# Segment attention in a six-layer decoder: from one batch per step to two batches and half of the heads per step, with the projections as three fp32r products

## The edit

A step is now a pair of batches times half of the heads, so there are still eight. A chunk product has 512 columns (both batches), and there are eight chunks and four v products in a step. Weights and activations are split into a high and a low part in fp32r, and each product becomes three fp32r products accumulated in the same bank. Per step three of the eight final adds of the rotary step run on DVE instead of POOL. The output accumulates over the two half-head steps in one bank and is added to `x` once per pair. The weights come in six pieces, each split as it arrives; the transposition of `x` is spread over the start; buffers are lent from `q_stack` and `k_stack`, so the zeroing of `q_stack` moves from DVE at the program's start to POOL at the layer's end.

```diff
-                dve.memset(q_stack[32:64].bitcast(F32), 0.0)
-                dve.memset(q_stack[64:128].bitcast(F32), 0.0)
...
+    PAIR = 2
     STEPS = BATCHES
+    COLS = PAIR * SEQ
+    PT = COLS // 128
+    PS = COLS // SEG
...
+    C = A_CHUNKS // 2
+    H = HEADS // 2
+    PIECE = 512
...
+    units = [(bt, par) for bt in range(PT) for par in range(2)]
...
+    NCH = 2 * C
+    chunk_list = [(which, c) for c in range(C) for which in "qk"]
+    NV = PT
+    DVE_ADDS = (1, 3, 5)
     products = [("chunk", 1, c) for c in range(NCH)] + [("v", 1, n) for n in range(NV)]
-    in_slot = (2, 2, 2, 2, 2, 2, 2, 2)
...
+    in_slot = (2, 1, 2, 1, 2, 1, 1, 1)
...
+        body, at = [("xs", 1, 0)] if g == 1 else [], 0
+        for u in range(NU):
+            mine, at = products[at:at + in_slot[u]], at + in_slot[u]
+            body.append(("scores", 0, u + 2) if u + 2 < NU else ("scores", 1, u + 2 - NU))
+            if u in (3, 5, 7):
+                body.append(("heads", 0, (u - 3) // 2))
+            body += mine[:1]
+            body.append(("norm", 0, u + 1) if u + 1 < NU else ("norm", 1, 0))
+            body.append(("probsT", 0, u))
+            body += mine[1:]
+            if u in (4, 6):
+                body.append(("out", 0, (u - 4) // 2))
+            if u in (2, 4, 6):
+                body.append(("pv", 0, u // 2 - 1))
+        body += [products[at], ("pv", 0, 3), ("out", 0, 2), ("heads", 0, 3), ("out", 0, 3)]
+        if g == 1:
+            body.append(("add", 0, 0))
+        assert at + 1 == len(products)
+        return body
+
+    bodies = [body_of(g) for g in range(2)]
+    first = [("xT", 0, 0), ("xs", 0, 0)] + [("chunk", 0, c) for c in range(NCH)]
+    first += [("xT", 0, 1), ("xT", 0, 2), ("xT", 0, 3), ("scores", 0, 0), ("v", 0, 0), ("scores", 0, 1), ("v", 0, 1), ("norm", 0, 0)]
+    first += [("v", 0, n) for n in range(2, NV)] + [("rest", 0, 0)]
...
+        lent = chip["q_stack"][:].bitcast(F32).rearrange("p a b c -> p (a b c)")
+        w_raw, xT = lent[:, 0:NW], lent[:, NW:NW + TILES * 128]
+        w_part = [sb(f"w_{p}", [128, NW], F32R) for p in ("high", "low")]
+        xs = [sb(f"xs_{p}", [128, COLS], F32R) for p in ("high", "low")]
...
+        k_lent = chip["k_stack"][:].bitcast(F32).rearrange("p a b c -> p (a b c)")
+        swapped = [k_lent[:, PS * H * A_DK + COLS * r:PS * H * A_DK + COLS * (r + 1)] for r in range(RING)]
+        own_term = sb("term", [128, RING // 2, COLS])
+        terms = [lent[:, NW + TILES * 128 + COLS * r:NW + TILES * 128 + COLS * (r + 1)] for r in range(RING // 2)]
+        term = terms + [own_term[:, r, :] for r in range(RING // 2)]
...
+                for i, at in enumerate(PIECES):
+                    sp.dma_start(w_raw[:, at:at + PIECE], a["L0_attn_W_qkv"][:, at:at + PIECE]).then_inc(w_in[i], 16)
...
+                def low(i):
+                    at = PIECES[i]
+                    pool.wait_ge(w_high, i + 1)
+                    pool.tensor_tensor(w_part[1][:, at:at + PIECE], w_raw[:, at:at + PIECE], w_part[0][:, at:at + PIECE],
+                                       ALU.subtract).then_inc(pool_w_low, 1)
...
-                        pool.tensor_tensor(swapped[:, r, :], swapped[:, r, :], chip["seg_sin"], ALU.mult).then_inc(sin_ready, 1)
-                        pool.wait_ge(sin_ready, after(s, NCH, n + 1))
-                        pool.tensor_tensor(dst, term[:, r, :].rearrange("p (s t) -> p s t", t=SEG),
-                                           swapped[:, r, :].rearrange("p (s t) -> p s t", t=SEG), ALU.add).then_inc(term_used, 1)
+                        pool.tensor_tensor(by_batch(swapped[r]), by_batch(swapped[r]), cos_sin("seg_sin"), ALU.mult)\
+                            .then_inc(sin_ready, 1)
+                        if n not in DVE_ADDS:
+                            pool.wait_ge(sin_ready, after(s, NCH, n + 1))
+                            if n == 0 and (s[0] is not None or s[1] >= 2):
+                                pool.wait_ge(scores_free, after((s[0], s[1] - 2), NU, NU + 2))
+                            pool.tensor_tensor(rotated(g, n), by_segment(term[r]), by_segment(swapped[r]), ALU.add)\
+                                .then_inc(term_used, 1)
+                        if n == 1 and at_start(s):
+                            low(2)
+                    elif what == "rest":
+                        low(4)
+                        low(5)
...
                 pool.wait_ge(pv_full, (STEPS - 1) * NP)
-                pool.wait_ge(term_used, STEPS * NCH)
-                for i, (lo, hi) in enumerate(((32, 64), (64, 128))):
+                pool.wait_ge(term_used, STEPS * (NCH - DVE_SHARE))
+                for i in range(2):
+                    pool.wait_ge(proj_full[i], STEPS * NPROJ)
+                filled = 0
+                for stack, value in (("k_stack", TWO_MINUS_ONES), ("q_stack", 0.0)):
+                    for lo, hi in ((32, 64), (64, 128)):
+                        pool.memset(chip[stack][lo:hi].bitcast(F32), value).then_inc(stacks_filled, 1)
+                        filled += 1
...
+                def high(i):
+                    at = PIECES[i]
+                    act.wait_ge(w_in[i], 16)
+                    act.activation(w_part[0][:, at:at + PIECE], w_raw[:, at:at + PIECE], ACT.Copy,
+                                   scale=A_DK ** -0.5 if i % 3 == 0 else 1.0).then_inc(w_high, 1)
...
+                    elif what == "xs":
+                        if at_start(s):
+                            act.wait_ge(xT_ready, 1)
+                        else:
+                            for i in range(2):
+                                act.wait_ge(proj_full[i], after((s[0], s[1] - 1), NPROJ, NPROJ))
+                        at = of_pair(s, COLS, 0)
+                        act.activation(xs[0][:], xT[:, at:at + COLS] if s[0] is None else xT[:, bass.ds(at, COLS)],
+                                       ACT.Copy).then_inc(xs_high, 1)
+                        if at_start(s):
+                            for i in range(2, 6):
+                                high(i)
...
+                def add_late(s, n):
+
+                    g, r = s[1] % 2, n % RING
+                    dve.wait_ge(sin_ready, after(s, NCH, n + 1))
+                    dve.tensor_tensor(rotated(g, n), by_segment(term[r]), by_segment(swapped[r]), ALU.add)\
+                       .then_inc(dve_term_used, 1)
...
+                    elif what == "xs":
+                        at = of_pair(s, COLS, 0)
+                        dve.wait_ge(xs_high, of_pair(s, 1, 1))
+                        dve.tensor_tensor(xs[1][:], xT[:, at:at + COLS] if s[0] is None else xT[:, bass.ds(at, COLS)],
+                                          xs[0][:], ALU.subtract).then_inc(xs_low, 1)
+                        if at_start(s):
+                            low(0)
+                            low(1)
...
-                        dve.tensor_tensor(term[:, r, :], bank, chip["seg_cos"], ALU.mult)
-                        dve.stream_shuffle(swapped[:, r, :], bank, [i ^ 1 for i in range(32)]).then_inc(proj_free[m % 2], 1)
+                        dve.tensor_tensor(by_batch(term[r]), by_batch(bank), cos_sin("seg_cos"), ALU.mult)
+                        dve.stream_shuffle(swapped[r], bank, [i ^ 1 for i in range(32)]).then_inc(proj_free[m % 2], 1)
+                        if n - 1 in DVE_ADDS:
+                            add_late(s, n - 1)
...
+                    elif what == "add":
+                        dve.wait_ge(y_full, after(s, PT, PT + PT))
+                        at = of_pair(s, PT, 0)
+                        rows = x[:, at:at + PT, :] if s[0] is None else x[:, bass.ds(at, PT), :]
+                        dve.tensor_tensor(rows, rows, y[:].rearrange("p (t d) -> p t d", d=D), ALU.add).then_inc(y_free, 1)
...
+                product = ((0, 0), (0, 1), (1, 0))
...
-                pe.wait_ge(wq_scaled, 1)
-                pe.wait_ge(memory_ready, 1)
-                pe.wait_ge(pmv_in, 16 * 2 * GS)
-                pe.wait_ge(xT_ready, 4)
...
+                    elif what == "xs":
+                        if at_start(s):
+                            pe.wait_ge(memory_ready, 1)
+                        pe.wait_ge(xs_low, of_pair(s, 1, 1))
                     elif what in ("v", "chunk"):
                         m = PROJ[what, n]
+                        if n == 0 and (g == 1 or at_start(s)):
+                            pe.wait_ge(w_low, 2 + g)
+                            if g == 1 or what == "v":
+                                pe.wait_ge(pool_w_low, 1 + 2 * g)
                         pe.wait_ge(proj_free[m % 2], after(s, NPROJ, m // 2 + 1))
                         if what == "v":
-                            t, at = n // 2, 2 * HEADS * A_DK + 512 * (n % 2)
-                            ins = mm(proj[m % 2][:], xs[:, b, 128 * t:128 * t + 128], w_qkv[:, at:at + 512], start=True, stop=True)
+                            at = 2 * HEADS * A_DK + PIECE * g
```

(118 more changed lines are left out.)

105 lines of the change are left out of this document (45 added, 60 removed).

## What the kernel has to compute

```python
x = x + _L0_attn_ref(_layernorm(x, axis=-1), g_norm, W_qkv, W_out, pm)
...
x = seq * rsqrt(mean(seq * seq) + eps) * g_norm
q, k, v = split(x @ W_qkv, 3)                       # W_qkv: 128 x 3072, 16 heads of 64
q = q * cos + _rotate_half(q) * sin                 # rotary, pairs of neighbouring rows
k = k * cos + _rotate_half(k) * sin
# folded into segments of 64 tokens; 16 memory keys and values (pm) before each segment's own
scores = einsum('bhid,bhjd->bhij', q, k) * dh ** -0.5
attn = softmax(where(mask, scores, NEG_INF))
out = einsum('bhij,bhjd->bhid', attn, v)
return out @ W_out                                  # W_out: 1024 x 128
```

## The kernel as it stood

| what | value |
| --- | --- |
| time before, median of 3 (lowest to highest) | 1332.78 us (1329.97 to 1334.55) |
| the profiled execution's own time, and its span | 1331.63 us, 1329.8 us |
| span, 60 to 340 us: where the segment layer's steps lie | granted clock 0.69 at 60:80, 0.81 at 80:120, 1.00 from 120 to 340 |
| busy in the 160 us from 120 to 280, instructions that touch the scores banks | PE 40.10 us in 680 instructions (a step has 136: 8 units of 17) |
| the same, instructions that touch the projection banks | PE 71.71 us, DVE 61.33 us, ACT 23.74 us |
| busy from 200 to 240 us | PE 39.35, DVE 28.49, ACT 26.80, POOL 31.11 us |
| DVE per unit, means in 60:280: maximum, reciprocal, normalisation | 482, 161, 739 ns |
| DVE clears q_stack ahead of everything, two memsets | 5178 ns each |
| POOL fills k_stack at the end of the layer, two memsets | 5210 and 5219 ns |

### One profiled run, no edit

One profiled execution on the slowest core, in us unless ns is written; L12 is line 12 of the kernel. 1 busy time (PEld: TensorE's weight loads), 2 busy tenths in 40 slices (PEclk: granted clock), 3 DMA queues, 4 the chain that ended last, 5 costly groups with the idle time before them and its releaser, 6 DMA issues. The chain is left out here.

```text
span 1329.8 us, 26469 instructions
## 1 busy us (share of the span) xinstructions
PE 1076.0 (81%) x9145; PEld 723.4 (54%) x9145; DVE 858.8 (65%) x2545; ACT 673.3 (51%) x1608; POOL 484.4 (36%) x632
## 2 busy tenths in 40 slices
PE   2379999999549999844999999379898899992783
PEld 2247677677425665523666666246565566661342
DVE  7646666665258787366666666388887666636565
ACT  1136666667215555535788787135554555551221
POOL 0256777778045242032211112444444443401000
PEclk9969999999769999966999999579999999995967
DMA  3500000000143231031000000433453323400001
GB/s 104 81 1 2 2 0 0 0 0 2 35 46 47 30 50 27 2 92 35 1 0 0 0 0 1 73 48 49 48 61 39 53 41 40 50 3 1 0 0 32
DMA packets 65147, 36.43 MB, mean 27 GB/s; under 512 B 31073, under 2 KB 59672, under 8 KB 64920
## 3 DMA queue, kind: packets, MB, share of 16 engines
q1 hardware_dynamic: 56912, 25.03, 10.9%
q0 software_dynamic: 6912, 9.52, 6.6%
q10 hardware_dynamic: 1224, 0.59, 0.2%
HBM read 12.43 MB, written 1.05 MB: 10 GB/s over the span
## 5 line engine op out<-in xcount | busy, mean ns | idle before, releaser
L1049 ACT ACTIVATE self_probs<-self_scores_exp 128x512 f32<-128x512 f32 x192 | 113.7, 596 | 99.1 <-PE self_scores_exp L1267 92.1
L1120 DVE TENSOR_REDUCE self_peak<-self_scores_max 128x2 f32<-128x512 f32 (+1 forms) x192 | 130.7, 686 | 35.3 <-PE self_scores_max L1240 33.9
L1620 DVE TENSOR_TENSOR moe_h_low<-moe_h,moe_h_high 128x512 fp32r<-128x512 f32 x128 | 88.1, 688 | 75.3 <-ACT moe_h_high L1608 74.8
L510 POOL TENSOR_TENSOR seg_swapped<-seg_swapped,table 128x256 f32<-128x256 f32 x128 | 99.3, 776 | 69.8 <-DVE seg_swapped L616 69.7
L558 ACT ACTIVATE seg_probs<-seg_scores,seg_neg_peak 128x80 f32<-128x80 f32 x256 | 80.4, 327 | 85.1 <-DVE seg_neg_peak L619 85.1
L1124 DVE CUSTOM_DVE_ANT_0 cross_unused<-cross_scores_max,mask_q 128x256 bf16<-128x256 f32 x256 | 93.5, 419 | 21.2 <-PE cross_scores_max L1240 21.0
L1605 ACT ACTIVATE moe_h<-moe_h,b 128x512 f32<-128x512 f32 x128 | 84.7, 662 | 37.5 <-PE moe_h L1652 32.4
L1049 ACT ACTIVATE cross_probs<-cross_scores_exp 128x512 f32<-128x512 f32 x128 | 73.9, 596 | 58.0 <-PE cross_scores_exp L1259 57.2
L664 PE MATMUL seg_proj<-seg_xs,seg_w_qkv 128*128 128x256 f32 x256 | 92.6, 451 | 6.8 <-ACT seg_xs L542 5.7
L1597 POOL TENSOR_TENSOR moe_acc<-moe_scaled,moe_acc 128x512 f32<-128x512 f32 x28 | 36.0, 1287 | 144.3 <-DVE moe_scaled L1630 144.3
L1608 ACT ACTIVATE moe_h_high<-moe_h 128x512 fp32r<-128x512 f32 x128 | 76.7, 599 | 4.2
(11 more groups left out here) (399 smaller groups left out, 2797.8 us busy)
## 6 DMA issues: line engine op xcount, KB each, us to landing
moe_raw<-in_L_ffn_W SPq DMA_DIRECT2D x16, 256.0 KB, 3.1
q_stack<-cross_part SPq DMA_DIRECT2D x48, 64.0 KB
k_stack<-cross_part POOLq DMA_DIRECT2D x48, 64.0 KB, 4.9
self_stages<-self_part SPq DMA_DIRECT2D x48, 64.0 KB
self_stages<-self_part POOLq DMA_DIRECT2D x48, 64.0 KB, 5.0
q_stack<-self_part SPq DMA_DIRECT2D x48, 64.0 KB
k_stack<-self_part POOLq DMA_DIRECT2D x48, 64.0 KB, 4.9
self_yT<-self_oT SPq DMA_DIRECT2D x128, 8.0 KB
```

What stands on the lines that cost most here:

```text
L510: pool.tensor_tensor(swapped[:, r, :], swapped[:, r, :], chip["seg_sin"], ALU.mult).then_inc(sin_ready, 1)
L1049: act.activation(probs[:, unit % RING, :], p2[unit % BANKS][:], ACT.Exp, scale=w["scale"]).then_inc(exp_done, 1)
L1120: dve.reduce_max(peak[:, b, qh, h:h + nh], p1[n % 2][:].rearrange("p (h k) -> p h k", h=nh), AX.X)\
L1620: dve.tensor_tensor(h_part[1][:, s % RING, :], h_ps[s % RING][:], h_part[0][:, s % RING, :], ALU.subtract).then_inc(h_low, 1)
```

## Expected

It took TensorE to bound the segment layer's steps, VectorE and GpSimd close behind. From 1333 us: 28 less for the steps, 4 more for split waits, 2 less at the start, 1 more for memsets: 1308 us, range 1288 to 1326.

## Timing with the edit

Run time went up by 5.9%.

| | before | after |
| --- | --- | --- |
| median (executions) | 1332.19 us (4) | 1408.07 us (4) |
| lowest to highest | 1329.97 to 1334.55 us | 1406.18 to 1412.58 us |
| span of the profiled execution | 1329.8 us | 1404.8 us |

The kernel is slower: ratio 1.0586, 95% interval 1.0561 to 1.0611. That is 76 us, where about 25 us less were forecast.

What follows compares the result with a forecast made beforehand.

Steps and rivals of the forecast that it cites:

- TensorE gets 4.3 us less work per step: Segment layer step: fp32 chunk and v products of 12.6 us become 36 fp32r products of 8.3 us; 34 us over eight steps.
- The first five slots hold 20 us of VectorE's work and 17.6 us of GpSimd's, partly overlapping: All eight chunks of a step in its first five slots; VectorE 20 us, GpSimd 17.6, TensorE about 16.
- The sum of 28 to 29 us for a step: Whole segment layer step after the change, 3 to 4 us less than before, 28 us over eight steps.
- The other slots and the tail take 12 us, TensorE's time at full clock: Rest of a step behind the first five slots: belongs to TensorE, about 12 us.
- TensorE's products were all priced at the full clock: Pricing of TensorE's work in the steps: 0.23 us for each fp32r product of 512 columns, 8.3 us per step.
- The start gains 2 us: Kernel start: products need not wait for all weights, against splitting and first scores waiting for eight chunks; 2 us gained.
- Every second step loses 1.3 us to the split of the activations: Before first scores of every second step, TensorE waits for ScalarE's and VectorE's split: 1.3 us, 4 us in all.
- the q_stack memsets cost 1 us: Memsets moved from VectorE's start to GpSimd's end, 20.8 us beside a last step of about 20: 1 us lost.
- The way to the other side: First five slots serial at 21 us, tail 12: step 33 us, kernel 1340 us; slower was given 0.07.

## Review

### Why the prediction was wrong

**The main cause.** A step of the segment layer takes 44.3 us instead of 32.5, because the rotary work of GpSimd and VectorE now holds up TensorE. A step has eight units of attention, and a slot is the time from the scores of one unit to those of the next. All eight chunks of 512 columns lie in the first five slots, and all must be through both engines before the next step's first scores, where half of them was enough before. With GpSimd's instructions cut to 64 of 512 columns, and the work of the other engines in the steps as in the changed kernel, the time fell from 1408.07 to 1342.79 us (one execution) and a step to 34.4 us: 65 of the 76 us hang on GpSimd's work.

It reaches TensorE in three ways, and closing one opens another:

- VectorE's normalisation is held while a GpSimd instruction runs. With the normalisation left out the kernel took 1385.71 us, 22 us less. With GpSimd's instructions cut in two the normalisation fell from 1152 to 738 ns, but GpSimd's work grew by about 3 us a step, and the kernel took 1414.37 us.
- VectorE's own late adds wait for GpSimd's sine products. With these adds given back to GpSimd the kernel took 1397.15 us, 11 us less, and the wait appeared again at the first scores (19.9 us in 220, where it was 11.7).
- The first scores wait for the last chunk, 2.3 us in a step. With the chunks spread over six slots instead of five that wait grew to 4 us, and the kernel took 1402.12 us.

It is not the amount of GpSimd's work that grew: it is busy for 18 us of a 44 us step, and was busy for 24 of 32.5 before. What changed is where the work lies. Before, 13.4 of the 24 us lay in slots 0 to 5 and the rest behind them; now all 18 lie in slots 0 to 5, which take 28.7 us instead of 17.0, and there the two engines stop each other in turn. That this crowding, rather than the doubled width of the instructions, is what makes the same work harmful was not tested by itself, and how the 65 us divide among the three ways was not separated.

**Step by step.**

- *TensorE gets 4.3 us less work per step.* Right in kind, a little high: a group of three fp32r products occupies 0.81 us (222.01 to 222.82 us), not 0.69, as the first of a group takes 0.34. So twelve groups are 9.7 us against about 12.6, which is 3 us saved. It was worth nothing, as TensorE was no longer the bound: running all the products twice left the time at 1401.02 us, and one fp32 product in place of each three gave 1395.55 us.
- *The first five slots hold 20 us of VectorE's work and 17.6 us of GpSimd's, partly overlapping.* This is the step that failed first. The sum of 28 to 29 us for a step leaves 16 to 17 us for these slots, and they took 24.0. VectorE's and GpSimd's work was added up each by itself, with no price for the waits between them, and the normalisation was priced at its old mean of 739 ns. It took 1152 ns, up to 1.61 us in these slots, because it was held behind GpSimd instructions now 1.3 us long. With GpSimd's work cut the same slots took 18.1 us.
- *The other slots and the tail take 12 us, TensorE's time at full clock.* They took 20.3 us, a miss as large as the first. With GpSimd's work cut they still took 16.2 us, so 4 us of the miss were an estimate that was too low. In the last slot and the tail, 9.8 us in both runs, the pv products wait 2.2 us for ScalarE's copy of the transposed probabilities, behind the copies of v. The 16 out products behind that wait take 3.0 us, against 2.05 at full clock. The stretch of 9.5 us that was read before the change (216.46 to 225.91 us) held four v products, not one; so it says little of a tail with one. Slots 5 and 6 lost 2.5 and 1.6 us through GpSimd: they took 4.7 and 5.9 us, against 2.2 and 4.2 when its work was cut. So even without GpSimd's part a step would have been 34.4 us and not 28 to 29.
- *TensorE's products were all priced at the full clock.* The granted clock fell to 0.82 over 120 to 340 us. TensorE idled 2.2 to 2.6 us before each stretch at 1.2 GHz that was looked at, and in those stretches the same work took nearly twice as long. Filling the gaps with repeated products gave 0.98 and cost no time. A step has 8.2 us of idle time on TensorE, and 36.1 us of busy time against 32 before, although it has less work.
- *The start gains 2 us.* It lost 9.8: the first scores start at 82.08 us instead of 72.28. The chunks did start 4 us earlier, at 54.10 instead of 58.22 us, but the first scores wait for all eight chunks through GpSimd and then for the second half of x: its normalisation, beside GpSimd's splitting of the weights, took 6.08 us for eight tiles, where the first half had taken 2.14.
- *Every second step loses 1.3 us to the split of the activations; the q_stack memsets cost 1 us.* Neither showed as a wait. The split of the step looked at ended at 220.31 us, beneath the out products that run until the scores at 221.08; the memsets ended at 412.97 us, before the layer's last product.
- *The way to the other side: the first five slots run serially through VectorE and GpSimd at 21 us, the tail stays at 12, and the kernel takes 1340 us.* This had the right mechanism for the first five slots, but it was too small in both terms (24.0 and 20.3 us), and a slower kernel got a chance of 7%.

On the hold: the Trainium skill, "SBUF — State Buffer", section "SBUF: two separate sides", says that GpSimd and VectorE share a port pair under an exclusive lock, which a VectorE instruction with two SBUF inputs contends for only against a GpSimd instruction that reads SBUF. The traces agree with that rule: the normalisation ended 0.35 us after the GpSimd product it ran into, the products that read PSUM kept 0.68 us, and in the kernel before the normalisation took 0.49 us beside the memset of k_stack.

### What to carry to other kernels

Before moving work to wider tiles, add up VectorE's instructions with two SBUF inputs and GpSimd's instructions of one stretch as a single queue, not as two, and look for what must all be done before the next stage may start. For the first five slots of this kernel that queue is 13 x 1.35 + 5 x 0.49 + 3 x 0.67 = 22 us by its own rows, an estimate of the least time if nothing overlaps in it. That is already more than the 16 to 17 us that the forecast left for them. No run tests this sum elsewhere. A saving on the engine that is the bound counts only until the next engine is reached: before the change VectorE and GpSimd were already busy for about 18 of 20 us in a stretch. If an engine that was the bound begins to wait for 2 us at a time, price TensorE's products at both clocks.

### What the runs showed of the hardware

- A GpSimd product of 128 x 512 fp32 took about 1.27 us where nothing held it, and one of 256 columns 0.72 us, so halving an instruction adds about 0.17 us. In the steps, with VectorE and GpSimd holding each other, it was 2 x 877 against 1411 ns.
- Holding works both ways: GpSimd's sine product took 1.62 us instead of 1.27 where it started behind a late add of VectorE (229.02 against 228.85 us).
- With every projection product run twice the granted clock rose from 0.82 to 0.98 over 120 to 340 us, and the kernel took no longer (1401.02 against 1408.07 us).
